# Feed-forward, last batch: the projections of all eight hidden tiles run ahead of the down products of batch 6, and the residuals of batch 6 run between the parts of the last comparison

## What was changed

For batch 6, TensorE issues the projections k = 6 and 7 of batch 7 first and all four down tiles of batch 6 after them. VectorE issues nothing of batch 6's residuals in iteration 6; they stand in iteration 7, one after `compare`'s last step, one after the first parts of the first `last_compare`, one after the low part of the first half, and one after the second keep step. `last_compare` is cut in two, `last_compare` and `last_keep`. The low part of the first half of batch 7 is taken by VectorE (`first_low_hm`, two operations of 128x1024) and no longer by GpSimd (one of 128x2048). `last_low_hm` of the first token half stands ahead of the second keep step.

```diff
--- before.py
+++ after.py
@@ -1399,6 +1399,13 @@
 XT_AFTER = {1: 0, 5: 1}
 
 
+def downs_after(b, k):
+
+    if isinstance(b, int) and b == B - 2:
+        return range(NT) if k == NK - 1 else ()
+    return DOWN_AFTER.get(k, ())
+
+
 def ffn_phase(nc, x1, out, shared):
     ctx = ExitStack()
     with ctx:
@@ -1544,7 +1551,6 @@
                 deviation(2 * i, 0)
                 low_hm(2 * i + 2, 0)
                 deviation(2 * i + 1, 1)
-            low_hm(7, 1)
             deviation(6, 0)
             deviation(7, 1)
 
@@ -1683,9 +1689,21 @@
                 dve.wait_ge(cmp_s, base)
                 shared.compare_firsts(1, tok)
                 shared.compare_rest(dve, 1, tok, base)
+
+            def last_keep(b, u):
+                base = CMP * (HALVES * b + 1) + LAST_CMP * u
+                tok = slice(D * u, D * u + D)
                 shared.count_and_keep(dve, tok, base)
                 dve.wait_ge(cmp_s, base + 10)
                 nc.vector.tensor_tensor(h[1][:, :, tok], h[1][:, :, tok], shared.c_yz[:, :, tok], ALU.mult).then_inc(cmp_s, 1)
+
+            def first_low_hm(b, par):
+
+                for r in range(2):
+                    dve.wait_ge(hm_hs, HIGHS * b + 1 + r)
+                    last = nc.vector.tensor_tensor(hm_l[par][:, 2 * r:2 * r + 2, :], h[0][:, 2 * r:2 * r + 2, :],
+                                                   hm_h[par][:, 2 * r:2 * r + 2, :].bitcast(f32), ALU.subtract)
+                last.then_inc(hm_ls[0], 1)
 
             def last_low_hm(b, par, u):
                 tok = slice(D * u, D * u + D)
@@ -1744,16 +1762,23 @@
                             shared.compare(dve, b, 1, k + 1)
                         if k >= 4:
                             shared.compare(dve, b + 1, 0, k - 4)
-                        if Dn and k in DOWN_AFTER:
-                            for t in DOWN_AFTER[k]:
+                        if Dn and not (isinstance(b, int) and b == B - 2):
+                            for t in downs_after(b, k):
                                 residual_and_statistics(b, t, par)
                     if not (isinstance(b, int) and b + 1 == B - 1):
                         shared.compare(dve, b + 1, 1, 0)
                 else:
+                    residual_and_statistics(b - 1, 0, 1 - par)
                     last_compare(b, 0)
+                    residual_and_statistics(b - 1, 1, 1 - par)
+                    last_keep(b, 0)
+                    first_low_hm(b, par)
+                    residual_and_statistics(b - 1, 2, 1 - par)
                     last_compare(b, 1)
-                    for u in range(2):
-                        last_low_hm(b, par, u)
+                    last_low_hm(b, par, 0)
+                    last_keep(b, 1)
+                    residual_and_statistics(b - 1, 3, 1 - par)
+                    last_low_hm(b, par, 1)
                     for t in range(NT):
                         residual_and_statistics(b, t, par)
                     for t in range(1, NT, 2):
@@ -1846,8 +1871,8 @@
                         project(b + 1, k, 1 - par)
                         if X and k in XT_AFTER:
                             transpose_x(b + 2, XT_AFTER[k])
-                        if Dn and k in DOWN_AFTER:
-                            for t in DOWN_AFTER[k]:
+                        if Dn:
+                            for t in downs_after(b, k):
                                 down(b, t, par)
                 else:
                     down_last(b, par)
```

## The computation

```python
x = _layernorm(x + attention(x))
x = _layernorm(x + ffn(x))

def ffn(x):                       # w_gate, w_up: 256 x 1024, w_down: 1024 x 256
    h = silu(x @ w_gate) * (x @ w_up)
    return sparsify_2to4(h) @ w_down

def sparsify_2to4(h):             # of each 4 neighbours, keep the 2 of largest magnitude
    g = h.reshape(B, S, I // 4, 4)
    _, idx = jax.lax.top_k(jnp.abs(g), 2)
    pos = jnp.arange(4)
    mask = (pos == idx[..., 0:1]) | (pos == idx[..., 1:2])
    return (g * mask).reshape(B, S, I)
```

## Baseline

| | before |
|---|---|
| median of 3 runs | 724.06 us (722.88 to 727.85) |
| profiled execution | 722.13 us, span 720.4 us |
| TensorE matmul busy, whole span | 662.0 us (92%) |
| VectorE busy, whole span | 561.4 us (78%) |
| ScalarE busy, GpSimd busy | 406.1 us (56%), 316.9 us (44%) |
| 680 to 690 us: TensorE, VectorE busy | 10.00, 7.88 us, granted clock 1.00 |
| 690 to 700 us: TensorE, VectorE busy | 8.24, 7.87 us, granted clock 1.00 |
| 700 to 710 us: TensorE, VectorE busy | 5.26, 9.06 us, granted clock 0.84 |
| 710 to 721 us: TensorE, VectorE busy | 2.29, 2.75 us, granted clock 0.81 |

### One profiled run, no edit

How to read it: one execution, slowest core, us unless ns; L and a number is a source line. 1 busy time by engine, 2 the same in 40 slices (tenths; PEclk the granted TensorE clock), 3 DMA queues, 4 the chain that set the end, 5 groups by cost and what they waited for, 6 DMA issues and landing times. The chain is left out here.

```text
span 720.4 us, 13794 instructions
## 1 busy us (share of the span) xinstructions
PE 662.0 (92%) x5264; PEld 489.3 (68%) x5264; DVE 561.4 (78%) x825; ACT 406.1 (56%) x578; POOL 316.9 (44%) x317
## 2 busy tenths in 40 slices
PE   7988788999999999998989988899999999999983
PEld 5665545656566665655546557698989898988873
DVE  5888656778786787877787386979898989798975
ACT  5650566676767777675666764545363536363522
POOL 4484876677767777632323133124132231404040
PEclk9996899999999999999999999999999999999998
DMA  4038536445555555558011102021120202010101
GB/s 127 30 101 182 143 111 195 129 139 171 136 173 157 151 161 150 149 155 278 26 60 34 59 1 89 30 88 59 31 65 23 87 0 87 0 59 0 59 1 58
DMA packets 48815, 67.61 MB, mean 94 GB/s; under 512 B 6456, under 2 KB 27448, under 8 KB 48760
## 3 DMA queue, kind: packets, MB, share of 16 engines
q1 hardware_dynamic: 47860, 65.23, 30.9%
q10 hardware_dynamic: 900, 1.64, 0.8%
HBM read 43.12 MB, written 23.07 MB: 92 GB/s over the span
## 5 line engine op out<-in xcount | busy, mean ns | idle before, releaser
L947 DVE TENSOR_REDUCE bmax<-mx_ps 128x8 f32<-128x1024 f32 (+1 forms) x148 | 180.8, 1222 | 76.0 <-PE mx_ps L1231 75.1
L784 ACT ACTIVATE prob<-ex_ps 128x1024 f32<-128x1024 f32 x160 | 163.7, 1023 | 85.4 <-PE ex_ps L1261 82.0
L614 POOL TENSOR_SCALAR_AFFINE_SELECT prob<-prob 128x512 f32<-128x512 f32 x128 | 84.7, 676 | 121.0 <-ACT prob L784 120.9
L1278 PE MATMUL pv_ps<-prob,v_sb 128*32 128x512 f32 (+3 forms) x1024 | 82.2, 439 | 1.2 <-POOL prob L614 1.2
L1216 PEld LDWEIGHTS mx_ps<-mask_b,half_id 64*128 64x128 bf16 x592 | 16.9, 94 | 77.6 <-DVE bmax L947 66.7
L1216 PE MATMUL mx_ps<-mask_b,half_id 64*128 64x128 bf16 x592 | 46.1, 235 | 21.3 <-DVE bmax L947 18.7
L1521 POOL TENSOR_TENSOR hm_l<-v_sb,hm_h 128x2048 fp32r<-128x2048 f32 x4 | 18.5, 4618 | 89.2 <-ACT hm_h L1582 89.2
L1521 POOL TENSOR_TENSOR k_st<-v_sb,q_st 128x2048 fp32r<-128x2048 f32 x3 | 13.9, 4623 | 75.5 <-ACT q_st L1582 75.5
L1278 PEld LDWEIGHTS pv_ps<-prob,v_sb 128*32 128x32 f32 x1024 | 25.4, 109 | 27.4 <-issue 23.3
L1568 ACT ACTIVATE g_sb<-ex_ps 128x512 f32<-128x512 f32 x28 | 16.5, 591 | 44.6 <-PE ex_ps L1784 44.6
L1830 PE MATMUL mi_ps<-wd_h,q_st 128*128 128x256 f32 x128 | 37.3, 291 | 3.4 <-DVE k_st L1700 3.4
(11 more groups left out here) (261 smaller groups left out, 1980.8 us busy)
## 6 DMA issues: line engine op xcount, KB each, us to landing
y_sb<-x SPq DMA_DIRECT2D x12, 512.0 KB, 4.0
xT_sb<-xT SPq DMA_DIRECT2D x8, 512.0 KB, 3.9
q_st<-q_parts SPq DMA_DIRECT2D x32, 128.0 KB, 2.7
k_st<-k_parts SPq DMA_DIRECT2D x32, 128.0 KB, 2.8
x<-y_sb SPq DMA_DIRECT2D x8, 512.0 KB, 3.2
xh<-x SPq DMA_DIRECT2D x8, 512.0 KB, 3.9
q_parts<-qk_rot SPq DMA_DIRECT2D x14, 256.0 KB, 3.2
k_parts<-qk_rot SPq DMA_DIRECT2D x14, 256.0 KB, 2.8
```

The lines of the kernel that those rows point to most:

```text
L614: nc.gpsimd.affine_select(out=block, in_=block, compare_op=ALU.is_ge, fill=0.0, base=0, pattern=[[0, n], [1, P]], channel_multiplier=-1).t ...
L784: nc.scalar.activation(out, ex_ps[:], ACT.Exp).then_inc(ex_act, 1)
L947: nc.vector.tensor_reduce(out=out, in_=src, axis=AX.X, op=ALU.max).then_inc(mx_read, 1)
L1278: last = nc.tensor.matmul(pv_ps[32 * g:32 * g + 32, P * kt:], v_sb[b % 2][:, kt, G4 * j + g, :], probs(g), start=kt == 0, stop=kt == 2, sk ...
```

## Measured

Faster: a run takes 0.87% less time than it did.

| | before | changed |
|---|---|---|
| median of 7 runs | 724.65 us (722.88 to 730.27) | 720.37 us (718.69 to 721.37) |
| ratio to before | | 0.9913, 95% interval 0.9885 to 0.9942 |
| profiled execution | 722.13 us, span 720.4 us | 720.83 us, span 719.1 us |
| tail: from the start of batch 7's k = 4 product to the end of the span | 720.4 - 675.34 = 45.06 us | 719.1 - 680.32 = 38.78 us |

The kernel became faster by 0.87%, which is 6.3 us of 724.65. The interval reaches from 4.2 to 8.3 us, so whether it is more or less than 1% stays open. The medians themselves differ by 4.28 us.

What follows compares the result with a forecast made beforehand. VectorE's program order was taken to set the end: its last low part some 3.0 us earlier, plus waits of 2.18, 0.35 and 0.43 us gone, made 6.0 us. Forecast 717.9 us, range 715.2 to 720.8 us.

Steps and rivals of the forecast that it cites:

- The waits for projections and for the last down tile: VectorE's last 45 us: idle 1.73 us for k = 7's projection and 2.06 us for batch 6's last down tile go, 3.79 us.
- a smaller one of 0.35: VectorE, last 45 us: one of two smaller waits, 0.35 and 0.43 us, counted as going too.
- some 3.0 us there: End of VectorE's last low part: predicted net some 3.0 us earlier.
- GpSimd's subtraction costs one comparison 1.65 us: First comparison of 128x512 beside GpSimd's 4.61 us subtraction: 2.34 us against 0.69, so 1.65 us back without it.
- moving it costs VectorE 0.8 us net: Subtraction moved to VectorE as two operations of 128x1024: 2.43 us added, against 1.65 us back.
- The first token half's low part ahead of the second keep step: Third residual of batch 7: VectorE's 2.18 us wait for TensorE goes, as TensorE has less left to do.
- 0.43 at the second: Second residual of batch 7: a smaller VectorE wait of 0.43 us, counted as going too.
- The store of batch 6 lands about when the last norm ends: Kernel's end: the last store waits for batch 6's store, landing about when the last norm ends; small loss.
- The way to end slower: Batch 6's down tiles hold VectorE at interleaved residuals while TensorE's clock falls: some 727 us; slower by over 1%, chance 0.03.

## Looking back

### Why the prediction was right

The prediction said 717.9 us, 6.2 us less than 724.06, from a sum of 6.0 us. The tail, which is the time from VectorE's product of gate and up for k = 4 of batch 7 to the end, became 6.28 us shorter, and the timed ratio stands for 6.3 us. That these agree so closely is in part luck: the ratio's interval reaches from 4.2 to 8.3 us, and the medians differ by 4.28 us. The measured median of 720.37 us lies in the range of 715.2 to 720.8 us, but only just. Medians of this kernel move by some microseconds: that of before was 724.06 us in the first 3 runs, 724.65 in 7 runs with these among them, and 726.57 in 25 others.

The main cause of the measured gain: VectorE's program order set the end, and the change took its waits out, for the projections and down products of TensorE and for GpSimd. Before, VectorE waited 0.35 and 1.73 us for the projections of k = 6 and 7 and 2.06 us for batch 6's last down tile, and one comparison was stopped for 1.65 us by GpSimd. Now the trace shows no wait of it from the k = 4 product to its last low part, which ends 4.03 us earlier although VectorE has 2.3 us more to do. Another 2.54 us come behind that, at TensorE, and 0.29 us are lost at the last store (4.03 + 2.54 - 0.29 = 6.28). Each part was shown by taking it back: with TensorE's old order alone the two waits for projections came back as 0.68 and 2.40 us and the tail grew by 3.31 us; with batch 6's residuals in one block it grew by 5.86 us; with the low part of the first token half taken late, by 2.43 us; with the first half's low part given back to GpSimd, by 3.68 us. These add up to far more than 6.28, because each part needs the others.

Point by point:

- **The waits for projections and for the last down tile go, 3.79 us, and a smaller one of 0.35.** Right: VectorE has no wait there any more. With GpSimd's 1.65 us and the added 2.27 us the sum for the end of the last low part is 4.14 + 1.65 - 2.27 = 3.52 us; 4.03 were measured. The prediction had some 3.0 us there, as it counted the 0.35 further on and the new low part at 2.43. The rows hold most of the remaining half microsecond. VectorE operations that follow one another without a wait overlap by about 0.08 us, and a wait loses that too, 0.23 us over the three waits. The second comparison began 1.26 us after the first keep step and not 1.14, and the two last low parts took 2.43 us together where they would take 2.33.
- **GpSimd's subtraction costs one comparison 1.65 us, and moving it costs VectorE 0.8 us net.** This is the step that was mis-sized for the new order. It was priced as a length read from the old timeline. What the runs show is that the subtraction stops a VectorE comparison with two SBUF operands until it ends. With the subtraction given back to GpSimd in the new order, one comparison stood for 5.04 us in place of 0.69, ended 0.55 us behind the GpSimd operation, and the tail was 3.68 us longer. In the old order the same move, alone, made the tail 0.56 us shorter. The reason for the difference is in the timelines: before, GpSimd worked from 691.07 to 695.68 us, while VectorE first waited for TensorE and then ran operations that were not stopped (a residual with one operand in PSUM took 0.42 us, as always), so that only the last 1.8 us hit a comparison. With the waits gone, comparisons stand there from the start. So the prediction's sum is close for the move and the reordering together, but the move was no price to pay: without it the reordering brings 2.60 us, not 6.28. The Trainium skill says the same of the mechanism (SBUF — State Buffer, "SBUF: two separate sides"): the port pair that VectorE and GpSimd share is "an exclusive lock, not a bandwidth split", and a VectorE operation with two SBUF inputs needs it against a GpSimd operation that reads SBUF. The traces agree: GpSimd ended at 695.68 and 698.78 us, and the comparisons held by it ended at 696.24 and 699.33.
- **The first token half's low part ahead of the second keep step takes away 2.18 us at the third residual, and 0.43 at the second.** Close: 0.35 us were left of the first and nothing of the second, and the stretch behind the last low part shrank by 2.54 us, where the two waits are 2.61. The prediction gave only half of the reason. It named the eight products that are done earlier, and these are some 0.95 us; TensorE's clock is more, some 1.5 us. Both are estimates from the rows: the 28 products ahead of the third residual took 5.02 us before (706.82 to 711.84), twenty took 2.56 us in the changed kernel (707.69 to 710.25), and eight more at 0.12 us would make that 3.51. That the whole wait would go was therefore partly luck, since the prediction gave no reason for the clock to stay up. Before, after idle times of 3.48 and 3.02 us, the products from 706.8 to 710.0 us had a granted clock of 0.50 and followed every 0.21 us; in the changed kernel, after 1.19 us of idling, they follow every 0.11 to 0.12 us at 1.00. With the low part of the first token half put back behind the second keep step, the idle time was 2.3 us, the clock 0.57 over the next 3.8 us, and the wait 2.65 us. What decides between the two clocks stays open: the idle time of 3.48 us, by itself, had left it up.
- **The store of batch 6 lands about when the last norm ends.** Nearly: it landed 0.35 us later (715.80 against 715.45), and the end of the kernel gave back 0.29 us.
- **The way to end slower**, VectorE held at the interleaved residuals by down tiles while the clock falls, did not come about. Each down tile was done before its residual's place. It was TensorE that waited, 0.66 us at the third down tile, at no cost: its clock stayed at 1.00, and it waited again later, 1.19 us for ScalarE.

### What to carry to other kernels

When one engine's program order sets the end, look for the work that only its neighbours' lateness delays: put the results that it waits for first in the other engine's order, and fill the time that the later results take with pieces of its own work that are ready. Do both: with the residuals' new places on VectorE but not the new order on TensorE the gain here was 3.0 us, with the new order but all residuals in one place 0.4 us, with both 6.3. Before pricing GpSimd work from an old timeline, see which VectorE operations it will meet in the new order. The same subtraction of some 4.7 us cost VectorE 1.65 us while it lay mostly over waits, and 4.35 us (5.04 - 0.69) when comparisons with two SBUF operands stood beside it all along.

When whole runs scatter by more than the change, measure from an operation that both kernels share to the end; it separated 2.4 us from 3.7 us in single profiles, where profiled spans of 720.4 and 719.1 us hid a gain of 6.3.

### What the runs showed of the hardware

- GpSimd's subtraction of 128x2048 (4.61 and 4.77 us) stopped a VectorE comparison of 128x512 with both operands in SBUF until 0.55 us after its own end. In the same stretch of the kernel before, a VectorE addition of 128x256 with one operand in PSUM took its usual 0.42 us, and two statistics that read one SBUF tile took 0.74 us together, as elsewhere.
- With small operations it was GpSimd that took longer. Its first step of a deviation (128x4) took 0.23 us alone and 1.11 us (707.90 to 709.01) beside a VectorE subtraction that had begun before it and ended at 708.93. Beside the comparisons of the kernel before it took 0.56 us, and they kept their 0.68 us.
- TensorE products of 256 columns followed every 0.11 to 0.12 us at a granted clock of 1.00 and every 0.21 us at 0.50. Idle times of 1.19 us in the changed kernel and of 3.48 us in the kernel before left the clock up; 2.3 us (low part late), 3.02 us (before, shortly behind the 3.48), 3.46 us (old order on TensorE) and 3.77 us (subtraction on GpSimd) were followed by the lower one. So the length of the last idle time alone doesn't tell which comes.
- Programs with the same work up to that point came to the same VectorE operation at 675.34 to 681.54 us in seven profiled executions. On the whole the scatter goes with the mean granted clock: of the 25 runs of the kernel before, three with 0.979 had spans of 722.5 to 723.5 us, and two with 0.962 and 0.963 had 728.6 and 729.8 us. What makes the clock differ is open.
